# Weight chunks loaded two at a time, the identity on another queue, and up products split into high and low halves

## The edit

It has three parts. The identity is loaded through ScalarE's queue instead of the third place of SyncE's. Chunk 1 is asked for only when both tiles of x have landed, and chunks 2 to 5 each when the chunk two places before has landed; chunks 6 to 9 follow without a wait. On TensorE, in the first block only, the products that add 2x to the output run before the transposes of the LayerNorm, three matmuls on zeros stand where they were, and a chunk's up products are two groups: the eight with high halves of the weights run one chunk ahead, and the four with low halves in the chunk's own turn.

```diff
--- before.py
+++ after.py
@@ -35,10 +35,12 @@
 CH = SC + E * I // P
 CW = 3 * D
 STAGES = 10
+ALONE = 5
 EARLY = 4
 BY_VECTOR = 1
 WARM_LN = {1: 6, 2: 11, 3: 10, 4: 10, 5: 4}
 WARM_START = 11
+WARM_WEIGHTS = 3
 WARM_COPY = 1
 WARM_ROPE = 3, 2, 4, 4
 WARM_MARK = 2, 4, 6
@@ -505,6 +507,8 @@
                 for q in range(NT):
                     nc.tensor.matmul(psY[q], ident2, tile(x, q), start=True, stop=False, skip_group_check=True)
 
+            if S is moe[0]:
+                add_x()
             ln_tensor(pe, S, moe_psT)
 
             def logits():
@@ -518,7 +522,7 @@
             def product(c, m, k, w, xs, first=False, last=False):
                 at = slice(c * CW + m * D + k * P, c * CW + m * D + (k + 1) * P)
                 return nc.tensor.matmul((h1(c), h3(c))[m], w[:, at], xs[:, k * SEQ:(k + 1) * SEQ], start=first, stop=last,
-                                        skip_group_check=(c == 0))
+                                        skip_group_check=(c == 0 or S is moe[0]))
 
             def first_up():
 
@@ -533,6 +537,23 @@
                     pe.wait_ge(S["xlo"], k + 1)
                     for m in range(2):
                         mm = product(0, m, k, w_hi, xT_lo, last=(k == KT - 1))
+                mm.then_inc(S["up"], 1)
+
+            def up_high(c):
+
+                pe.wait_ge(*((w_hi_done, c + (c < BY_VECTOR)) if c != BY_VECTOR else (vector_split, 1)))
+                if c >= SLOTS:
+                    pe.wait_ge(S["h_free"], c - SLOTS + 1)
+                for m in range(2):
+                    for k in range(KT):
+                        for xs in (xT_hi, xT_lo):
+                            product(c, m, k, w_hi, xs, first=(m == k == 0 and xs is xT_hi))
+
+            def up_low(c):
+                is_split(pe, c, 2)
+                for m in range(2):
+                    for k in range(KT):
+                        mm = product(c, m, k, w_lo, xT_hi, last=(k == KT - 1))
                 mm.then_inc(S["up"], 1)
 
             def up(c):
@@ -561,10 +582,15 @@
                     mm.then_inc(S["down"], 1)
 
             if S is moe[0]:
-                add_x()
+                keep_warm(WARM_WEIGHTS, src=zeros)
             first_up()
             for c in range(CH):
-                if c:
+                if S is moe[0]:
+                    if c + 1 < CH:
+                        up_high(c + 1)
+                    if c:
+                        up_low(c)
+                elif c:
                     up(c)
                 if S is moe[1] and c == 2:
                     pe.wait_ge(rope["x_new"], NT)
@@ -1312,8 +1338,12 @@
         def _(sp):
             for q in range(NT):
                 sp.dma_start(tile(x, q), x_in[q * P:(q + 1) * P, :]).then_inc(ld_x[q], 16)
-            sp.dma_start(cf[:, 0:FIRST], cf_in[:, 0:FIRST]).then_inc(ld_ident, 16)
             for c in range(CH):
+                if c == 1:
+                    for q in range(NT):
+                        sp.wait_ge(ld_x[q], 16)
+                elif 2 <= c <= ALONE:
+                    sp.wait_ge(ld_w[c - 2], 16)
                 if c >= STAGES:
 
                     is_split(sp, c - STAGES)
@@ -1353,6 +1383,7 @@
                         act.wait_ge(ld_w[c % STAGES], 16 * (c // STAGES + 1))
                         nc.scalar.activation(w_hi[:, c * CW:(c + 1) * CW], w_stage[c % STAGES], ACT.Copy).then_inc(w_hi_done, 1)
 
+            nc.scalar.dma_start(cf[:, 0:FIRST], cf_in[:, 0:FIRST]).then_inc(ld_ident, 16)
             moe_scalar(act, moe[0], split)
             rope_scalar(act, rope)
             moe_scalar(act, moe[1], lambda chunks: None)
```

## The program it belongs to

```python
x = x + 0.5 * L0_ffn(layernorm(x))    # mixture of experts: the block that the change touches
x = x + L0_attn(layernorm(x))
x = x + 0.5 * L0_ffn(layernorm(x))    # the same weights again
x = x + 0.5 * L1_ffn(layernorm(x))    # LoRA experts
x = x + L1_attn(layernorm(x))
x = x + 0.5 * L1_ffn(layernorm(x))

def L0_ffn(x):                        # 256 tokens x 256; E = 16 experts of I = 176, shared SH = 352
    scores = sigmoid(x @ gate_w.T)    # best 2 of 4 groups, then best 4 experts, weights sum to 1
    g = silu(x W1[e].T) * (x W3[e].T) * combine[:, e]
    y = sum over e of g[e] @ W2[e].T
    return y + (silu(x @ Ws1.T) * (x @ Ws3.T)) @ Ws2.T
```

## Where the time went without the edit

| What | Value |
|---|---|
| Median of 3 executions | 206.23 us (205.69 to 228.07) |
| The profiled execution: own time, span of its slowest core | 206.15 us, 204.3 us |
| TensorE matmul busy | 182.3 us, 89% of the span |
| VectorE, ScalarE, GpSimd busy | 132.9, 104.4, 63.4 us |
| GB/s in the first four of 40 slices of 5.1 us | 99, 277, 290, 349 |
| Transfer of a weight chunk, issue to landing (median) | 7.3 us |
| The two tiles of x: VectorE starts on each at | 3.03 and 4.60 us |
| First transpose on TensorE starts at | 6.96 us |

### Its profile

How to read it: one execution, slowest core, us unless ns; L and a number is a source line. 1 busy time by engine, 2 the same in 40 slices (tenths; PEclk the granted TensorE clock), 3 DMA queues, 4 the chain that set the end, 5 groups by cost and what they waited for, 6 DMA issues and landing times.

```text
span 204.3 us, 4248 instructions; the slowest of 8 cores (202.4 to 204.3 us)
## 1 busy us (share of the span) xinstructions
PE 182.3 (89%) x1601; PEld 139.7 (68%) x1601; DVE 132.9 (65%) x374; ACT 104.4 (51%) x245; POOL 63.4 (31%) x97
## 2 busy tenths in 40 slices
PE   7686899999998999898989999999999988898772
PEld 2464778888885455576659888888887746357540
DVE  2658286757658579997266639554656578878652
ACT  2379397776534177996335326233344103669410
POOL 0579999999950114000010000000000104700010
PEclk9999999999999999999799999999999999999997
DMA  5999976799000000000000000000000000000000
GB/s 99 277 290 349 331 245 203 207 287 282 18 0 0 3 0 3 2 3 0 0 3 2 0 3 0 3 0 0 5 0 0 3 0 0 0 0 3 3 0 27
DMA packets 4772, 13.54 MB, mean 66 GB/s; under 512 B 656, under 2 KB 1296, under 8 KB 4624
## 3 DMA queue, kind: packets, MB, share of 16 engines
q1 hardware_dynamic: 4752, 13.27, 21.9%
HBM read 13.14 MB, written 0.13 MB: 65 GB/s over the span
## 4 chain that ended last, share of the span: by engine, by line
PE 61%; DVE 19%; ACT 9%; DMA 4%; issue 3%; SPq 1%; POOL 0%; ACTq 0%; DVEq 0%
PE pp L520 28%; PE pp L555 15%; DMA scratch<-in_wall 4%; ACT scratch L721 3%; PE pp L277 2%; ACT scratch L730 2%; DVE scratch L687 2%; PE pp L842 2%; PE pp L973 2%; DVE nmax L681 1%; DVE xn L252 1%; PE pp L787 1%; DVE stats L236 1%; PE pp L757 1%; PE pp L800 1%
## 5 line engine op out<-in xcount | busy, mean ns | idle before, releaser
L520 PE MATMUL pp<-xT_hi,w_hi 128*128 128x256 bf16 x200 | 53.9, 273 | 1.4 <-DVE w_lo L1375 0.5
L520 PE MATMUL pp<-xT_hi,w_lo 128*128 128x256 bf16 x200 | 54.0, 273 | 0.3 <-POOL w_lo L1340 0.3
L520 PE MATMUL pp<-xT_lo,w_hi 128*128 128x256 bf16 x200 | 53.5, 272 | 0.0
L1340 POOL TENSOR_TENSOR w_lo<-scratch,w_hi 128x256 bf16<-128x256 f32 x72 | 49.7, 727 | 3.2 <-ACT w_hi L1354 3.2
L270 POOL TENSOR_TENSOR lnt<-lnt 128x2 f32<-128x2 f32 (+1 forms) x6 | 4.1, 690 | 116.4 <-DVE lnt L242 116.4
L469 ACT ACTIVATE silu<-pp 128x256 f32<-128x256 f32 x50 | 18.7, 378 | 30.9 <-PE pp L520 30.9
L349 DVE TENSOR_TENSOR QKT<-silu,pp 128x256 f32<-128x256 f32 x44 | 18.4, 419 | 23.0 <-ACT silu L469 22.8
L555 PE MATMUL pp<-w_hi,ghi 128*128 128x256 bf16 x100 | 27.2, 272 | 3.4 <-DVE glo L361 3.4
L555 PE MATMUL pp<-w_hi,glo 128*128 128x256 bf16 x100 | 27.3, 273 | 0.0
L555 PE MATMUL pp<-w_lo,ghi 128*128 128x256 bf16 x100 | 27.2, 272 | 0.0
L478 ACT ACTIVATE ghi<-g 128x256 bf16<-128x256 f32 x50 | 20.6, 411 | 13.0 <-DVE g L354 10.5
(11 more groups left out here) (189 smaller groups left out, 287.8 us busy)
## 6 DMA issues: line engine op xcount, KB each, us to landing
scratch<-in_wall SPq DMA_DIRECT2D x25, 384.0 KB, 7.3
wm<-in_wmisc SPq DMA_DIRECT2D x1, 2312.0 KB, 14.1
cf<-in_const_f SPq DMA_DIRECT2D x1, 353.0 KB, 4.7
x<-in_x SPq DMA_DIRECT2D x2, 128.0 KB, 2.9
cb<-in_const_bf SPq DMA_DIRECT2D x1, 224.0 KB, 5.5
out<-x_own SPq DMA_DIRECT2D x1, 128.0 KB, 2.0
cf<-in_const_f SPq DMA_DIRECT2D x1, 72.0 KB, 3.4
gate<-in_gate SPq DMA_DIRECT2D x1, 16.0 KB, 4.8
```

The lines of the kernel that those rows point to most:

```text
L520: return nc.tensor.matmul((h1(c), h3(c))[m], w[:, at], xs[:, k * SEQ:(k + 1) * SEQ], start=first, stop=last, skip_group_check=(c == 0))
L1340: nc.gpsimd.tensor_tensor(w_lo[:, at], tile(w_stage[c % STAGES], m), w_hi[:, at], ALU.subtract).then_inc(w_lo_done, 1)
```

## Timing with the edit

New time over old: 1.0199, so slower.

The changed kernel takes 210.46 us (median of 4 runs, 209.31 to 210.68); its ratio to the kernel before is 1.0199, 95% interval 1.016 to 1.0238. It is slower by about 2%. In some executions the cores of one die show a lower granted clock and the time is some per cent longer (228.07 before is one); the ratios leave these out. The profiled execution took 210.5 us, with a span of 208.6 us on its slowest core, core 2; before, the slowest was core 6 with 204.3 us.

The account below looks back on a forecast made before the run. The prediction took TensorE in the first half-block to be bound by VectorE's late expert routing, behind chunk 3's transfer. Gains of 2.0 and 0.9 us, less 0.3 for bubbles, made 2.6 us: 203.6 us, range 202.0 to 205.6.

Parts of the forecast that it names:

- The step that failed: First half-block weight transfers: two in flight should bring chunk 3 in at about 10.2 us, 2.0 us less.
- The deduction of 0.3 us for bubbles between dependent transfers: Weight transfers that wait for one another: 0.3 us taken off the 2.9 us gain, leaving 2.6 us.
- the 2.0 us of gain: Chunk 3's landing, 12.22 us before, expected about 2.0 us earlier because fewer chunks share the transfers.
- The strongest way to a slower kernel: Half-empty queue, chunks 5 to 9 late, casts delaying SiLUs: routing 1.5 us later, 207.8 us; slower by over 2% 0.04.
- One reading: First half-block: after the 1.28 us table load, routing runs on VectorE without rest until TensorE restarts at 21.25.
- what was gained or lost in the first block reached its end: TensorE, after one more 0.40 us wait, has no gap to 59.52, so savings before 21 us reach the end in full.
- the 0.9 us forecast: TensorE, ahead of the second down product: eight of chunk 5's twelve products move into idle time, saving 0.9 us.
- The two tiles of x did not come earlier: Transfers at the start: identity, x and chunk 0 were to come earlier, so logits would not hold the score back.
- The limit that GpSimd's low halves were to set: GpSimd's low halves, unbroken from 11.76 to 59.18 us, cap the gain near 4 us; said not to bind.

## Afterwards

### Why the prediction was wrong

**The outcome and its cause.** The prediction was 203.6 us, range 202.0 to 205.6; the kernel takes 210.46. The main cause is the pacing of the weight transfers: two in flight do not fill the DMA queue. On the slowest core, 173 GB/s arrived while just two were in flight (8.60 to 12.70 us), and 289 in the same stretch with ten chunks asked for at once. With the pacing waits alone added to the kernel before, it took 212.12 us (ratio 1.0231); with them taken out of the changed kernel, it took 205.99 us (0.9982). With only chunk 1's wait for x kept, it took 207.14 us (1.0009), so by the times most of the loss is the depth of the queue. The later start has a share that these runs do not settle, as the intervals of the last two ratios overlap.

**Where it failed.** The step that failed was that two transfers in flight would bring chunk 3 in by 10.2 us, because 1.9 MB arrive by then in the kernel before. That took the rate of a full queue for a queue that the change itself empties. The deduction of 0.3 us for bubbles between dependent transfers was the mis-sized term: chunk 3 landed at 12.74, so the 2.0 us of gain became a loss of 0.5 us. A chunk with one other in flight took 3.65 and 4.13 us from issue to landing. Two chunks are 0.79 MB, and 0.79 MB in 4.13 us is 190 GB/s: the rate could have been bounded before by asking how long one short transfer takes alone. The first tile of x, 0.13 MB, was already there to read in the kernel before: issued at 0.73, in use at 3.03, and so about 2.3 us for something that by estimate needs 0.4 us at 300 GB/s.

The Trainium skill, page "DMA: Bandwidth & Descriptors", section "Anatomy of one DMA — SWDGE (gpsimd) path", puts the fixed part of one transfer from GpSimd's queue at about 2 us, most of it the wait for the confirmation of the last byte. These transfers are SyncE's, but the 2.3 us of the first tile is of that size, though no run here splits it into its parts; by that rule, a transfer that is only asked for after another has landed pays such a part again.

**The rival that came true.** Chunk 3's 0.5 us is the smaller part. The strongest way to a slower kernel was named rightly: a half-empty queue, then chunks 5 to 9 together and late, and ScalarE's in-order casts holding up the SiLUs behind them. Chunk 6 was cast at 20.40 instead of about 17.2, the third SiLU began at 21.15 instead of 17.93, and TensorE's second down product started 3.42 us later (21.25 to 24.67). The rival's price was 1.5 us, less than half of that, and it was given too small a chance. (Its 207.8 us is a small slip: 206.23 and 1.5 make 207.7.) One reading stood in its way: that from the table load on the routing runs on VectorE without rest. In the trace of the kernel before, VectorE waits 1.18 us for ScalarE's first SiLU, which stands behind the cast of chunk 4, so ScalarE's queue was on this path already. ScalarE's rows, then VectorE's:

```profile
14.47 0.84 ACT L1354 ACTIVATE w_hi<-scratch 128x768 bf16<-128x768 f32 x1
15.21 0.64 ACT L469 ACTIVATE silu<-pp 128x256 f32<-128x256 f32 x2
```

```profile
15.68 0.42 DVE L347 TENSOR_TENSOR g<-silu,pp 128x256 f32<-128x256 f32 x1 [1.18 <-ACT silu L469]
```

**The part left out.** A longer wait also cost TensorE its clock. After idling 2.6 to 4.1 us ahead of that product, five of the six cores in question ran at the lower level of 1.2 GHz for a while, with a mean granted clock of 0.66 to 0.82 in the lower of the two windows from 20 to 30 us; one, after 3.36 us, kept 1.00. The other two cores idled 1.37 us and kept 1.00. On the slowest core this added 1.56 us. With twelve matmuls on zeros in the wait the clock stayed full on every core in these windows and the kernel took 208.66 us (1.011 instead of 1.0199, with overlapping intervals).

The Trainium skill, page "TensorE: Matmul & The Clock Gate", section "Wait — 56ns, not 53.3ns?", has matmuls starting N / 1.2 GHz apart at the lower level, which is, by estimate, 0.213 us for 256 columns. The trace agrees: 25.43 to 25.64.

**What held.** The casts and SiLUs on ScalarE, the routing on VectorE and then TensorE were the path, and on the slowest core what was gained or lost in the first block reached its end: +3.42 to the second down product, +1.56 from the lower clock and -0.87 from the new order make the 4.11 us by which the second block starts later. The eight products with high halves that run one chunk ahead were worth the 0.9 us forecast (0.87 in the trace). In the kernel without pacing the time falls by only 0.18%, interval from 0.43% less to 0.07% more. In its single profile the slowest core began the second block 0.65 us earlier and took 0.5 us longer behind it, and four cores had a granted clock of 0.59 to 0.88 in the windows between 10 and 20 us, against two before; both may be where the rest went. No run tested that. The identity came 1.0 us earlier (ScalarE used it at 4.00 instead of 5.01) and chunk 0's cast 0.6 us earlier, and neither was on the path. The two tiles of x did not come earlier (3.82 instead of 3.03, 4.88 instead of 4.60). The limit that GpSimd's low halves were to set did not bind: on the slowest core TensorE waited nowhere for them from 20 us on.

### What to carry to other kernels

A change that limits how many transfers are in flight changes the rate itself: price it by the bytes in flight over one transfer's time from issue to landing (190 GB/s here, and 173 measured), and not by the rate of the full queue. Depths between two and ten were not run. Ordering transfers so that an urgent one comes first is bought with the ones behind it; look at the first five consumers, not at the next one, and above all where an in-order engine mixes casts of late data with work on the critical path. An added wait on TensorE is to be priced with the slower matmuls that may follow it.

### What was not expected of the hardware

With two 384 KB transfers in flight the slowest core received 173 GB/s (8.60 to 12.70 us, mean DMA share 0.67), and with ten asked for at once 289 in the same stretch of the kernel before (share 1.01). Between 10 and 15 us, which takes in the start of the next transfers, the eight cores received 141 to 211 GB/s, against 273 to 314. Chunk 3, asked for as one of ten at about 4, landed at 12.20; asked for at 8.61 as one of two, it landed at 12.74. So for that chunk the depth moved the landing by 0.5 us only, and the loss was in the stream behind it: chunk 6, asked for at 13.12 just ahead of three more, took 7.25 us. And the fall of the clock that ten of 48 cores show behind the first block, two of them in the kernel before, goes with about 1.6 us more in a core's span, as much as the lower clock in the first block cost the slowest core.
